# Slots of the routing layer norm, the logits and two projections in an attention kernel with expert routing

**Profiler page.** How to read it: one execution, slowest core, us unless ns; L and a number is a source line. 1 busy time by engine, 2 the same in 40 slices (tenths; PEclk the granted TensorE clock), 3 DMA queues, 4 the chain that set the end, 5 groups by cost and what they waited for, 6 DMA issues and landing times.

```text
span 1580.5 us, 37749 instructions
## 1 busy us (share of the span) xinstructions
PE 1428.5 (90%) x14578; PEld 638.9 (40%) x14578; DVE 1199.3 (76%) x2434; ACT 1057.6 (67%) x2139; POOL 651.9 (41%) x535
## 2 busy tenths in 40 slices
PE   3799999999999999999999999899999988599997
PEld 1222322333333434334344343243343432268996
DVE  6788888888877777877877778678778686547774
ACT  2388788788777687676776766676767666235562
POOL 2545565466422423236233342262453211335554
PEclk9699999999999999999999999899999999889999
DMA  6444534443323343324332332233334211167771
GB/s 177 126 119 136 146 105 123 120 122 98 93 79 89 105 102 93 107 79 112 94 95 71 102 92 75 75 107 86 86 86 103 76 32 40 46 214 273 258 247 61
DMA packets 119479, 175.82 MB, mean 111 GB/s; under 512 B 26273, under 2 KB 85895, under 8 KB 114696
## 3 DMA queue, kind: packets, MB, share of 16 engines
q1 hardware_dynamic: 111376, 158.50, 35.3%
q0 software_dynamic: 5888, 14.24, 2.7%
q10 hardware_dynamic: 2048, 0.83, 0.2%
HBM read 102.33 MB, written 51.18 MB: 97 GB/s over the span
## 4 chain that ended last, share of the span: by engine, by line
PE 31%; DVE 11%; issue 4%; DMA 4%; ACT 4%; POOL 1%; SPq 0%; POOLq 0%; DVEq 0%; ACTq 0%
DVE negmax L1221 7%; PE psK L467 6%; PE psO L742 5%; PE psM L467 4%; PE psS L467 4%; PE psS L765 4%; PE psK L796 3%; ACT probs L1030 3%; DMA stack<-mrows 1%; DVE xn L1169 1%; DMA rows_scratch<-xn,scatter_to 1%; PE psM L881 1%; DMA recipB<-recip_scratch 1%; PE psK L694 1%; DVE mrows L1323 1%
## 5 line engine op out<-in xcount | busy, mean ns | idle before, releaser
L1221 DVE TENSOR_REDUCE negmax<-psS 128x1 f32<-128x512 f32 (+3 forms) x1536 | 868.7, 615 | 238.5 <-PE psS L765 120.5
L1030 ACT ACTIVATE probs<-psK 128x512 f32<-128x512 f32 (+3 forms) x1536 | 755.1, 546 | 320.8 <-PE psK L796 193.0
L742 PE MATMUL psO<-probs,V 128*32 128x256 f32 (+1 forms) x5632 | 441.2, 385 | 7.5 <-ACT U L1022 5.7
L765 PE MATMUL psS<-stack 48*128 48x512 f16 (+3 forms) x1536 | 283.0, 365 | 52.6 <-DVE negmax L1221 48.4
L796 PE MATMUL psK<-stack 50*128 50x512 f16 (+3 forms) x1536 | 276.5, 356 | 17.3 <-ACT probs L1030 11.9
L765 PEld LDWEIGHTS psS<-stack 48*128 48x128 f16 x1536 | 74.1, 93 | 362.0 <-DVE negmax L1221 309.1
L742 PEld LDWEIGHTS psO<-probs,V 128*32 128x32 f32 x5632 | 112.2, 108 | 190.5 <-issue 111.8
L796 PEld LDWEIGHTS psK<-stack 50*128 50x128 f16 x1536 | 76.0, 95 | 50.5 <-ACT probs L1030 25.6
L1439 POOL TENSOR_TENSOR rstd<-lnt,minus_half 128x4 f32<-128x4 f32 x24 | 24.8, 1032 | 168.3 <-DVE lnt L1161 168.2
L1453 POOL CAST shared<-shared 128x512 f16<-128x512 f32 x8 | 4.9, 609 | 192.7 <-ACT shared L1052 192.7
L1571 POOL DMA_INDIRECT out_dram<-stack,put_to x32 | 76.7, 2397 | 17.9 <-issue 9.1
(11 more groups left out here) (192 smaller groups left out, 2072.9 us busy)
## 6 DMA issues: line engine op xcount, KB each, us to landing
spare<-in_L_ffn_w_dram SPq DMA_DIRECT2D x32, 1024.0 KB, 6.2
parts_scratch<-parts SPq DMA_DIRECT2D x192, 128.0 KB
stack<-parts_scratch SPq DMA_DIRECT2D x96, 256.0 KB
stack<-parts_scratch SPq DMA_DIRECT2D x96, 128.0 KB
packed<-U SPq DMA_DIRECT2D x192, 64.0 KB
recipB<-recip_scratch SPq DMA_DIRECT2D x48, 256.0 KB
shared<-shared SPq DMA_DIRECT2D x48, 128.0 KB, 2.0
probs<-back_scratch POOLq DMA_DIRECT2D x16, 258.0 KB, 3.1
```

The costliest lines, as they stand in the source:

```text
L742: mm = nc.tensor.matmul(psO[32 * i:32 * i + 32, q0:q1], v_of(par)[:, kt, 2 * g + i % 2 + PAIRS * (i // 2), :], probs[:, (unit + i % 2) % P ...
L765: mm = nc.tensor.matmul(psS[:, banks[hh], 0:n], stack_of(par, 0)[rows, hp, qt * P:(qt + 1) * P], stack_of(par, 1)[rows, hp, 0:n], start=Tr ...
L1030: nc.scalar.activation(probs[:, t % P_RING, i, q0:T], psK[:, S_BANKS[t][i], q0:T], ACT.Exp, scale=SM_SCALE / (1 if b.kind == "A" else WSCA ...
L1221: nc.vector.tensor_reduce(negmax[:, g % 2, at:at + 1], psS[:, S_BANKS[u // 2][j], 0:n], AX_X, ALU.max, negate=True).then_inc(s["max_done"], 1)
```

**Starting point.**

| what | value |
|---|---|
| median of 3 runs | 1580.36 us (1577.78 to 1584.71) |
| the profiled execution | 1582.31 us, span 1580.5 us |
| mean granted TensorE clock | 0.972 |
| TensorE matmul busy | 1428.5 us (90%) |
| VectorE busy | 1199.3 us (76%) |
| ScalarE busy | 1057.6 us (67%) |
| GpSimd busy | 651.9 us (41%) |

**Task.**

```python
x = x + attn(layernorm(x), W_qkv, b_qkv, W_out, b_out)                # 16 heads of 16, full
x = x + xattn(layernorm(x), ctx, ...)                                 # causal(x) + cross(x, ctx), then Wp
x = x + ffn(layernorm(x), Wg, w1, w2)
# xattn:
y = softmax(where(causal, q @ k.T * scale, -inf)) @ v
y = y + softmax(qc @ kc.T * scale) @ vc
# ffn:
gate = softmax(xr @ Wg); idx = argmax(gate, 1); gates_s = gate[idx]
loc = place of the token among those of its expert; valid = loc < C
combined = (relu(dispatched @ w1) @ w2)[idx, loc] * (gates_s * valid)
```

**Modification.** The table changes, and the loop of the logits now does the share of its part. In cross units: the routing layer norm's two halves of the statistics go from slots 6 and 9 to 1 and 2, and its two halves of the scaling from 11 and 12 to 9 and 10; the value projections start and end one slot earlier; the fourth projection goes from slot 18 to 17; the logits go from slot 22 into halves at 22 and 23; and the five filler matmuls at slots 12 and 15 are dropped. In causal units the second projection is spread over slots 16 to 18 instead of 17 and 18.

```diff
@@ -72,22 +72,22 @@
     "AC": {"v0": (0,), "v1": (2,), "ctxT0": (7,), "proj0": (10,), "proj1": (11,), "proj2": (14, 15), "proj3": (17, 18),
            "out0": (22,), "out1": (30,), "load": (0, 3, 3, 6, 7, 9, 9, 10), "split": (8, 10, 12, 15, 18),
            "store": (12, 14, 17, 20), "recip": 8, "norm": 12, "attn": 15, "bias": 0},
-    "BB": {"v0": (0,), "v1": (2,), "xT0": (8,), "xT1": (10,), "proj0": (14, 15), "proj1": (17, 18),
+    "BB": {"v0": (0,), "v1": (2,), "xT0": (8,), "xT1": (10,), "proj0": (14, 15), "proj1": (16, 18),
            "proj2": (20,), "proj3": (22, 23), "out0": (26, 27), "out1": (30, 31),
            "ln": (0, 0, 4, 5), "ln_mid": 1, "load": (1, 1, 1, 5, 6, 6, 8, 8), "split": (10, 11, 14, 19, 20, 23),
            "store": (16, 20, 21, 25),
            "recip": 7, "norm": 11, "attn": 20, "back_from": 2},
-    "CC": {"v0": (1, 2), "v1": (3, 4), "ctxT0": (7,), "proj0": (9,), "proj1": (10, 12), "proj2": (14, 15), "proj3": (18,),
-           "zT0": (19,), "zT1": (20,), "logits0": (22,), "out0": (24,), "count0": (28,), "out1": (28,),
+    "CC": {"v0": (0, 1), "v1": (2, 3), "ctxT0": (7,), "proj0": (9,), "proj1": (10, 12), "proj2": (14, 15), "proj3": (17,),
+           "zT0": (19,), "zT1": (20,), "logits0": (22, 23), "out0": (24,), "count0": (28,), "out1": (28,),
            "load": (1, 2, 3, 6, 7, 8, 9, 10), "split": (8, 10, 13, 15, 18), "store": (12, 14, 17, 20), "recip": 8, "norm": 11,
-           "attn": 20, "bias": 2, "route": (6, 9, 11, 12), "chain": (23, 25, 26, 28, 28, 29), "exp": 24,
+           "attn": 20, "bias": 2, "route": (1, 2, 9, 10), "chain": (23, 25, 26, 28, 28, 29), "exp": 24,
            "scatter": (30, 30, 31, 31), "back": 16, "out": 15},
     "end": {"out0": (8,), "out1": (9,), "zT0": (19,), "zT1": (20,), "logits0": (22,), "count0": (25,), "recip": 5, "norm": 6,
             "attn": 7, "route": (12, 13, 14, 15), "chain": (22, 23, 23, 25, 25, 25), "scatter": (28, 28, 28, 28, 28, 28, 28, 28),
             "back": 15, "out": 14, "back_from": 2},
 }
 WARM_JOB = {"A": {5: 2, 7: 2}, "C": {25: 2}}
-WARM_END = {"AA": {6: 2}, "AB": {6: 2, 7: 2}, "BB": {6: 2}, "CC": {12: 3, 15: 2}}
+WARM_END = {"AA": {6: 2}, "AB": {6: 2, 7: 2}, "BB": {6: 2}}
 NO_ROW = 65536
 NEG = -1e30
 LN_EPS = 1e-5
@@ -876,7 +876,7 @@
                         elif name == "logits":
                             pe.wait_ge(s["zT_out"], b.at("zT_out", 2))
                             pe.wait_ge(w_in, 16 * 9)
-                            for tt in range(TT):
+                            for tt in range(TT * part // n_parts, TT * (part + 1) // n_parts):
                                 for k in range(FT):
                                     mm = nc.tensor.matmul(psM[:, tt * E:(tt + 1) * E], zT[:, k, tt * P:(tt + 1) * P],
                                                           wg[:, k, :], start=k == 0, stop=k == FT - 1)
```

**After the run.**

| kernel | median | range | runs |
|---|---|---|---|
| before | 1582.53 us | 1577.78 to 1590.41 | 4 |
| after | 1563.59 us | 1563.05 to 1568.45 | 4 |

A forecast was written before the change was run, and what follows sets the result against it. In cross units TensorE, VectorE and ScalarE were taken to limit in turns. The terms 3.5 + 5.6 + 5 + 2 made about 16 us off 1580 us, some hidden behind another engine: 1566 us, range 1556 to 1581.

The forecast's parts named there:

- Start of the unit: Cross units: half a value projection brought into slot 0 fills TensorE's 0.53 us wait in slot 1; 3.5 us in 7 units.
- Filler and layer norm: Cross units, slots 6 to 17: dropping five filler matmuls and moving layer norm work earlier relieves TensorE and VectorE; 5.6 us.
- Hand-over to routing: Transposes of normalised rows wait 0.89 us for ScalarE; the fourth projection one slot earlier recovers half of about 10 us: 5 us.
- Logits in halves: Cross units' logits: halves spread the run of thin matmuls that a stretch at clock 0.50 follows; 2 us allowed.
- Causal projection: Causal units: cutting the projection into three counts as nothing, the same matmuls put in another slot.
- The way to the other side: Cross units: without filler and with split logits, TensorE gets the low clock more often; 1597 us; slower by over 0.5%: 0.09.

**Why the prediction was right.**

The kernel went from 1582.53 to 1563.59 us where 1566 us had been forecast from 1580.36 us. The largest cause is the routing layer norm's move out of slots in which VectorE was the limit and in which its scaling could fall beside a GpSimd multiplication: alone it took the kernel from 1584.61 to 1576.71 us, a ratio of 0.9945 (0.9919 to 0.9971). The causal projection spread over one more slot is second, 0.9952 alone. The six parts measured one by one add up to 1.32% (0.06% slower for the filler; 0.55, 0.11, 0.16, 0.08 and 0.48% faster for layer norm, logits, fourth projection, values and causal projection), and together they gave 1.3%. Each of the six carries an interval of about 0.3% to either side, so this agreement is no proof that the parts simply add.

The forecast summed four gains: 3.5 us from the start of the unit, 5.6 us from filler and layer norm, 5 us from the hand-over to routing and 2 us from the logits. The direction and most of the mechanisms were right. That the number came out so near is in part luck: two terms were too large, one of the two largest gains had been put at nothing, and a stall that the layer norm's move removes wasn't in it.

- **Start of the unit, forecast 3.5 us.** The value projection did fill TensorE's hole in slot 1: alone, slots 0 to 4 took 8.87 instead of 9.26 us, 2.7 us in seven units. In the whole change these slots took 9.28 us, because the layer norm's statistics moved in. The mechanism was right, and the room that it made went to the layer norm.
- **Filler and layer norm, forecast 5.6 us, the filler named first.** Mis-sized, and its credit misplaced. Both together shortened slots 5 to 12 of a cross unit from 13.78 to 12.90 us, 6 us in seven units, and neither did so alone (13.67 and 13.55 us): TensorE's filler and VectorE's layer norm were limits side by side. But taking the filler away gave nothing in time, alone (ratio 1.0006) or as the last part (1564.38 us with it, 1563.59 us without). It gave 0.4 us a unit in the slots, while half clock took 105.2 us a run against 93.5 us before. The layer norm gave what both had been given and more, for two reasons that the forecast lacks. The last cross unit, which has no projections, fell from 33.4 to 29.4 us in its first 19 slots with the layer norm moved alone (30.9 us in the whole change). And in the old place its scaling on VectorE, 0.40 us in the median, took up to 2.6 us when it began beside GpSimd's multiplication of the attention output by the reciprocal sums: in the last cross unit of all seven traces with the old place and in 6 of 42 others, which lost 2 to 5 us each; in none of the seven traces with the new one.
- **Hand-over to routing, forecast 5 us.** Before the last transposes TensorE waited for a copy on ScalarE, which waited for GpSimd to finish the low half of the fourth projection. Moving that projection one slot earlier removed the wait: alone, slots 17 to 21 took 8.21 instead of 8.86 us, 3.9 us in six units. In the whole change they gave 1.8 us in the six units, since the wait came and went with the DMA of the reciprocal sums: where GpSimd could begin its multiplication 23.2 us after the unit's start there was none, where it began after 26.5 us TensorE stood 1.05 us again.
- **Logits in halves, forecast 2 us.** Right on the mechanism and about the size. At full clock halves cost the same as one run (7.54 and 7.57 us for slots 22 to 25). What they change is how often the clock is halved behind them: 8 of 42 units instead of 26 of 42 over fourteen traces, with about 1.35 us lost each time. With the logits put back into one piece the whole change took 1569.3 us.
- **Causal projection, forecast nothing.** The step that failed outright: "the same matmuls, put in another slot". The new third, in slot 16, comes before a place in slot 17 at which TensorE had stood 0.55 us for ScalarE's exponentials in every causal unit; that wait is gone, and slots 17 and 18 lose matmuls. Over six traces without the spread and six with it slots 13 to 21 of the eight causal units took 125.0 and 121.6 us in the mean, 3.4 us less, and alone the kernel ran at 0.9952 (0.9923 to 0.998).
- **The way to the other side, more stretches of half clock, 1597 us.** The price of 2.5 us a dip was too high: one cost about 1.35 us at the logits. (By its own terms, 14 dips of 2.5 us less 16 us, the sum is 1599 us.) With the filler away alone half clock took about 12 us a run more, which fits; in the whole change it took 79.8 us a run, less than the 93.5 us of the kernel before, and the halves of the logits were followed by it less often.

Added up by stage, the two traces differ so: slots 5 to 12 of the six cross units with projections and routing took 5.5 us less, their slots 13 to 16 3.8 us (a single stall of about 5 us in the trace before is in it), 17 to 21 1.8 us, 22 to 25 2.0 us; the eight causal units took 3.9 us less and the last cross unit 2.5 us.

The forecast also left out a give-back: faster slots run into transfers that don't speed up with them. The wait for the stored row maxima before the exponentials' scores grew from 12.0 to 20.8 us, weight loads and matmuls together. With the third group's maxima stored one slot earlier it was 11.5 us, slots 13 to 16 of the cross units went from 7.38 to 6.37 us, and the kernel took 1560.28 us: less came out at the end than went off the wait, because slots 17 to 21 of the cross units and slots 5 to 12 of the causal ones grew by 2.6 and 4.6 us.

Three things stay open. The causal projection's time alone shows about 4 us beyond its slots, which the intervals don't settle, and the whole change without this part or without the fourth projection's move wasn't run. Why a scaling beside GpSimd's multiplication takes so long, and what it costs by itself, was read from traces and not tested by moving the multiplication. And whether the two kernels with earlier maxima are faster than the whole change (ratios 0.9824 and 0.9817 with intervals of 1.2 to 1.4% width, against 0.987) wasn't settled either.

**What to carry to other kernels.**

Work moved between slots pays where the engine that does it is the limit in the old place and has room in the new one: read each slot's busy times per engine, and take the unit with the fewest jobs as a case of its own. Look for single instructions that take several times their median, and for what ran beside them. Matmuls spread into a slot just before the engine would wait for another engine are free as long as that wait lasts, even if their number stays the same. A schedule with fixed slots gives part of a gain back at the next transfer that keeps its time, so the issue of that transfer has to move with it; and filler should be judged by time over many runs, not by the slots that it lengthens.

**What the runs showed of the hardware.**

The granted clock differs between executions of the same program, and it carries much of the spread: the kernel before ran from 1574.74 to 1594.2 us in 31 runs of one job, and by a straight line through those runs 1 us at half clock goes with about 0.37 us of time.

A VectorE instruction can take several times its usual time beside a GpSimd one: the scaling of 128x256 float32 (median 0.40 us) took 1.6 to 2.6 us when it began while GpSimd multiplied 128x1024 float32 (2.4 us), while row-maxima reductions beside the same multiplication took 1.29 us for two, as elsewhere.

The logits' matmuls write 128x16 and each has a 128x128 weight load, eight of which took 0.97 us. The timeline of one unit of the kernel after shows the clock falling even where they are split, behind the second eight (the same 128x256 matmuls, 0.64 us before and 1.08 us behind):

```profile
1003.66 0.64 PE L742 MATMUL psO<-probs,V 128*32 128x256 f32 x8
...
1004.86 0.97 PEld L881 LDWEIGHTS psM<-wg,shared 128*128 128x128 f32 x8 [0.24 <-issue]
...
1005.85 1.08 PE L742 MATMUL psO<-probs,V 128*32 128x256 f32 x8
```

The granted clock was 1.00 (2.4 GHz) in the first of these lines and 0.50 (1.2 GHz) in the last. In the kernel before, slots 22 to 25 of one unit had a mean clock of 0.81 in 8.94 us, which is 3.4 us at half clock, and were 1.37 us longer than at full clock. The Trainium skill, TensorE: Matmul & The Clock Gate, under "HAM oscillation — how this bites in real kernels", reckons the cost of throttled time as that time times one half, which would be an estimated 1.7 us; the trace, with 1.37 us, agrees on the kind and is a little lower. That part of this time was waiting anyway would explain it, but wasn't shown.
